# A vision tower with routed experts: logits in halves, routing earlier, blocks without POOL's drain, 101 tiles

**Trace summary.** How to read it: one execution, slowest core, us unless ns; L and a number is a source line. 1 busy time by engine, 2 the same in 40 slices (tenths; PEclk the granted TensorE clock), 3 DMA queues, 4 the chain that set the end, 5 groups by cost and what they waited for, 6 DMA issues and landing times. The chain is left out here.

```text
span 1941.8 us, 50714 instructions
## 1 busy us (share of the span) xinstructions
PE 1726.4 (89%) x14292; PEld 1406.8 (72%) x14293; DVE 1220.2 (63%) x3850; ACT 835.6 (43%) x1918; POOL 973.9 (50%) x1555
## 2 busy tenths in 40 slices
PE   5779999899899989989989998999838999999997
PEld 4557676676667767666767766676618999999996
DVE  2337777768676777767767776777754444444542
ACT  1245555555555555545554555555502222222221
POOL 5334555454554545555454555545114555555553
PEclk9789999999999999999999999999858999999999
DMA  4453434344443444444343444434201111111111
GB/s 131 102 130 99 116 92 112 98 100 119 86 112 92 105 100 105 117 95 106 96 111 85 108 118 88 114 70 111 59 21 36 45 43 43 43 41 43 44 43 29
DMA packets 170211, 165.53 MB, mean 85 GB/s; under 512 B 122246, under 2 KB 139122, under 8 KB 169850
## 3 DMA queue, kind: packets, MB, share of 16 engines
q1 hardware_dynamic: 153466, 142.33, 29.8%
q0 software_dynamic: 13440, 19.84, 3.6%
q10 hardware_dynamic: 3072, 0.61, 0.2%
HBM read 113.53 MB, written 48.92 MB: 84 GB/s over the span
## 5 line engine op out<-in xcount | busy, mean ns | idle before, releaser
L1007 DVE TENSOR_REDUCE nmax<-s_bank 98x2 f32<-98x392 f32 x768 | 418.4, 562 | 330.3 <-PE s_bank L667 320.6
L869 ACT ACTIVATE prob<-st_bank 98x392 f32<-98x392 f32 x768 | 373.9, 494 | 286.0 <-PE st_bank L685 278.6
L667 PE MATMUL s_bank<-kst,qst 96*98 96x196 bf16 x1536 | 274.9, 262 | 60.1 <-DVE nmax L1007 53.6
L667 PEld LDWEIGHTS s_bank<-kst,qst 96*98 96x98 bf16 x1536 | 162.6, 127 | 170.7 <-DVE nmax L1007 108.6
L685 PE MATMUL st_bank<-qst,kst 98*98 98x196 bf16 x1536 | 264.9, 255 | 14.5 <-ACT prob L869 8.3
L1148 POOL TENSOR_TENSOR qkT<-qkT,part 96x448 f32<-96x448 f32 x112 | 115.7, 1033 | 232.6 <-ACT part L778 232.3
L1430 ACT ACTIVATE hT<-h_bank 128x768 f32<-128x768 f32 x102 | 82.7, 811 | 342.5 <-PE h_bank L1388 335.8
L1396 PE MATMUL y_bank<-x_sb,hT 128*128 x1224 | 216.0, 326 | 0.6 <-DVE y L1501 0.6
L588 PE MATMUL work<-wqk_sb,hnT 96*112 96x384 f32 x448 | 176.4, 517 | 41.7 <-ACT hnT L778 41.5
L1396 PEld LDWEIGHTS y_bank<-x_sb,hT 128*128 128x128 f32 x1224 | 196.5, 190 | 1.1 <-issue 0.9
L685 PEld LDWEIGHTS st_bank<-qst,kst 98*98 98x98 bf16 x1536 | 159.6, 127 | 42.5 <-issue 21.0
(11 more groups left out here) (128 smaller groups left out, 3026.6 us busy)
## 6 DMA issues: line engine op xcount, KB each, us to landing
x_sb<-xT_dram SPq DMA_DIRECT2D x112, 336.0 KB, 3.4
parts<-part SPq DMA_DIRECT2D x384, 73.5 KB, 3.1
qst<-parts SPq DMA_DIRECT2D x384, 73.5 KB, 2.3
kst<-parts SPq DMA_DIRECT2D x384, 73.5 KB, 2.3
token_rows<-h SPq DMA_DIRECT2D x16, 594.1 KB, 4.7
x_sb<-w_dram SPq DMA_DIRECT2D x1, 2304.0 KB, 10.8
qst<-nT ACTq DMA_DIRECT2D x128, 4.6 KB
expert_lists<-tok_now,place_i POOLq DMA_INDIRECT x112
```

Source lines behind the costliest of these rows:

```text
L667: mm = pe.matmul(s_bank[hd % S_BANKS][0:QC, k * TOK:(k + 1) * TOK], qst[0:SK, f, s, k * QC:(k + 1) * QC], kst[0:SK, f, s, :], start=True, ...
L869: act.activation(prob[:, prob_of(i, slot), :, :], st_bank[slot % 2][0:QC, 0:2 * TOK].rearrange("p (k t) -> p k t", k=2), ACT.Exp, scale=fl ...
L1007: dve.tensor_reduce(nmax[:, :, stack_of(hd)], s_bank[hd % S_BANKS][0:QC, 0:2 * TOK].rearrange("p (k t) -> p k t", k=2), AX.X, ALU.max, neg ...
```

**Old kernel.**

| | us |
|---|---|
| median of 3 runs | 1941.94 (1940.18 to 1948.16) |
| profiled execution, its time | 1944.3 |
| its span | 1941.8 |
| TensorE busy in the span | 1726.4 (89%) |
| VectorE busy | 1220.2 (63%) |
| POOL busy | 973.9 (50%) |
| ScalarE busy | 835.6 (43%) |

**Reference program.**

```python
h = patches @ W.T + b                                  # 64 x 196 x 768 -> 192
n = layernorm(h)
q, k, v = n @ wq.T + bq, n @ wk.T + bk, n @ wv.T + bv  # 12 heads of 16, partial rope on q and k
h = h + softmax(q * 16 ** -0.5 @ k.T) @ v @ wo.T + bo
n = layernorm(h)
top = argmax(n @ Wg + bg)                              # one of 4 experts
h = h + (gelu(n @ W1[top] + b1[top]) @ W2[top] + b2[top])
```

**Change tried.** The logits are taken from the raw rows with centred gate weights (each weight row has its mean taken off once at the start), and are multiplied by the reciprocal deviation at the routing; each tile's four dot products are two jobs of two. The second norm's aggregation moves from the residual's job to slot 0 of the next step. The transposes of the normed rows, the V products, ScalarE's reads of the output bank, the routing and the list writes get other slots. Both blocks end without POOL's drain. The tile table is made by VectorE in the first block, ahead of the shift of the expert weights. There are 101 expert tiles.

```diff
-NFT = 102
+NFT = 101
-MAKE = (dict(patchA=0, patchB=2, badd=2, bn=2, aggr=2, norm=4, trH=6, qk=7, trQ=10, mid=11, low=11),
-        dict(patchA=4, patchB=4, badd=4, bn=4, aggr=4, norm=6, trH=9, qk=10, trQ=14, mid=14, low=16))
-V_SLOTS = (7, 8, 10, 10)
+MAKE = (dict(patchA=0, patchB=2, badd=2, bn=2, aggr=2, norm=4, trH=5, qk=7, trQ=10, mid=11, low=11),
+        dict(patchA=4, patchB=4, badd=4, bn=4, aggr=4, norm=6, trH=8, qk=10, trQ=14, mid=15, low=16))
+V_SLOTS = (8, 9, 10, 11)
...
-D_SLOTS = ((1, 8), (1, 8), (10,), (1, 8))
-ROUTE = ((2, "hot", 0), (2, "route", 4), (2, "place", 5))
-LISTS = (0, 0, 4, 4, 7, 7, 11)
+D_SLOTS = ((1, 5, 8, 9), (1, 5, 8, 9), (8, 9), (1, 5, 8, 9))
+ROUTE = ((1, "hot", 10), (2, "route", 0), (2, "place", 1))
+LISTS = ((2, 5), (2, 6), (3, 5), (3, 5), (3, 6), (3, 11), (3, 11))
...
-        parts["d"] = [(slot, "D", t) for slot, t in zip(D_SLOTS[step], D_TILES[step])]
+        parts["d"] = [(0, "moments2", D_TILES[step])]
+        parts["d"] += [(slot, "D", (t, half)) for slot, (t, half) in zip(
+            D_SLOTS[step], itertools.product(D_TILES[step], range(2)))]
...
-            block = ctx.enter_context(nc.Block())
+            block = ctx.enter_context(nc.Block(no_gpsimd_drain=True))
...
-                            if slot == 6:
+                            if slot == 7:
                                 read_o(image, 0, None if start_up else bd.bank(i, "trO", 1))
-                            if slot == 10:
+                            if slot == 11:
                                 read_o(image, 1)
...
-                def logits(bd, i, t):
+                def logits(bd, i, t, half):
...
-                    dve.wait_ge(rstd2_made, T + 1)
-
-                    wait(dve, logit_made, T)
-                    chain(dve.tensor_scalar(hn2[:, :], h2[:, par, t, 0:E], h2[:, par, t, E:E + 1],
-                                            h2[:, par, t, E + 1:E + 2], ALU.subtract, ALU.mult), hn2_made, T + 1)
-                    for e in range(NE):
-                        ins = dve.tensor_tensor_reduce(junk[:, e, :], hn2[:, :], wg_sb[:, e, :], 1.0, 0.0, ALU.mult,
-                                                       ALU.add, logit[:, e, t:t + 1])
+
+                    wait(dve, logit_made, 2 * T + half)
+                    for e in range(2 * half, 2 * half + 2):
+                        ins = dve.tensor_tensor_reduce(junk[:, e, :], h2[:, par, t, 0:E], wg_sb[:, e, :], 1.0, 0.0,
+                                                       ALU.mult, ALU.add, logit[:, e, t:t + 1])
                     ins.then_inc(logit_made, 1)
...
+                    step(dve.tensor_tensor(logit[:, :, :], logit[:, :, :], over_experts(h2[:, par, :, E + 1]),
+                                           ALU.mult))
...
                 all_bodies(dve, run)
+                tile_table()
                 dve.wait_ge(w1_loaded, 16 * 8)
...
-        block = whole.enter_context(nc.Block())
+        block = whole.enter_context(nc.Block(no_gpsimd_drain=True))
```

More of the change, by code:

```diff
@@ L28 @@
+import itertools
 from contextlib import ExitStack
@@ L106, in jobs_of @@
         parts["route"] = [(slot, job, 0) for s, job, slot in ROUTE if s == step]
-        if step == 3:
-            parts["list"] = [(slot, "list", t) for t, slot in enumerate(LISTS)]
+        parts["list"] = [(slot, "list", t) for t, (s, slot) in enumerate(LISTS) if s == step]
     if make_next:
@@ L139, in body_jobs @@
     if kind == "tail":
-        return [jobs_of(0, False, (True, True, False), False), jobs_of(1, False, (False, True, False), False),
+        return [jobs_of(0, False, (True, True, False), False), jobs_of(1, False, (False, True, True), False),
                 jobs_of(2, False, (False, False, True), False),
@@ L285, in build @@
         w1_loaded = sem("w1_loaded")
+        table_step = sem("table_step")
+        table_made = sem("table_made")
         pick_step = sem("pick_step")
@@ L350, in build @@
             stats2 = s1("stats2", [TP, 2, 6])
-            hn2 = s1("hn2", [TP, E])
+            wg_mean = s1("wg_mean", [TP, NE])
+            count_i = s1("count_i", [1, 3, NE], I32)
+            tiles_of = s1("tiles_of", [1, NE])
+            tiles_f = s1("tiles_f", [1, 2, NE])
+            past = s1("past", [1, 3, NFT])
+            te = s1("te", [1, 3, NFT])
             shift_rows = s1("shift_rows", [4 * NE, HID])
@@ L401, in build @@
             rstd2_made = sem("rstd2_made")
-            hn2_made = sem("hn2_made")
+            wg_step = sem("wg_step")
             logit_made = sem("logit_made")
@@ L411, in build @@
             PARTS_INC = 16 * 2 * 3
-            HOT_STEPS, ROUTE_STEPS = 6, 11
-            block = ctx.enter_context(nc.Block())
+            HOT_STEPS, ROUTE_STEPS = 7, 12
+            block = ctx.enter_context(nc.Block(no_gpsimd_drain=True))
             @block.sync
@@ L932, in residual, with moments2 @@
                         dve.bn_stats(stats2[:, t % 2, :], h2[:, par, t, 0:E]).then_inc(stats2_made, 1)
+                def moments2(bd, i, tiles):
+                    group, par, _ = bd.finished(i, "D")
                     for t in tiles:
@@ L957, in hot_experts @@
                 def hot_experts(bd, i):
-                    group, _, _ = bd.finished(i, "route")
+                    group, par, _ = bd.finished(i, "route")
                     n = [0]
@@ L963, in step @@
                         chain(ins, route_step, group * ROUTE_STEPS + n[0])
-                    dve.wait_ge(logit_made, group * NT + NT)
+                    dve.wait_ge(logit_made, 2 * (group * NT + NT))
+                    dve.wait_ge(rstd2_made, group * NT + NT)
+                    step(dve.tensor_tensor(logit[:, :, :], logit[:, :, :], over_experts(h2[:, par, :, E + 1]),
+                                           ALU.mult))
                     step(dve.tensor_tensor(logit[:, :, :], logit[:, :, :], over_tiles(bg_sb[:, :]), ALU.add))
@@ L1036, in do_jobs @@
                         elif job == "D":
-                            logits(bd, i, arg)
+                            logits(bd, i, *arg)
+                        elif job == "moments2":
+                            moments2(bd, i, arg)
                         elif job == "hot":
@@ L1075, in _ @@
                 dve.tensor_copy(identb[:, :], ident[:, :]).then_inc(consts_set, 1)
+                chain(dve.tensor_reduce(wg_mean[:, :], wg_sb[:, :, :], AX.X, ALU.add), wg_step, 1)
+                chain(dve.tensor_scalar(wg_mean[:, :], wg_mean[:, :], 1.0 / E, None, ALU.mult), wg_step, 2)
+                chain(dve.tensor_tensor(wg_sb[:, :, :], wg_sb[:, :, :],
+                                        wg_mean[:, :].unsqueeze(2).to_broadcast([TP, NE, E]), ALU.subtract), wg_step, 3)
                 for c in range(2):
@@ L1094, in _, with tile_table, step @@
                 dve.memset(onT[KC:KC + 1, :, :], 1.0).then_inc(consts_set, 1)
+                def tile_table():
+                    n = [0]
+                    def step(ins):
+                        n[0] += 1
+                        ins.then_inc(table_step, 1)
+                        dve.wait_ge(table_step, n[0])
+                    step(dve.tensor_tensor(tiles_f[:, 0, :], places[0:1, :], base_sb[0:1, :], ALU.subtract))
+                    step(dve.tensor_scalar(count_i[:, 0, :], tiles_f[:, 0, :], float(FT - 1), None, ALU.add))
+                    step(dve.tensor_scalar(count_i[:, 1, :], count_i[:, 0, :], 7, None, ALU.arith_shift_right))
+                    step(dve.tensor_copy(tiles_of[:, :], count_i[:, 1, :]))
+                    step(dve.tensor_copy(tiles_f[:, 1, 0:1], tiles_of[:, 0:1]))
+                    for e in range(1, 3):
+                        step(dve.tensor_tensor(tiles_f[:, 1, e:e + 1], tiles_f[:, 1, e - 1:e], tiles_of[:, e:e + 1], ALU.add))
+                    for e in range(3):
+                        step(dve.tensor_scalar(past[:, e, :], tvec[:, :], tiles_f[:, 1, e:e + 1], None, ALU.is_ge))
+                    step(dve.tensor_tensor(te[:, 0, :], past[:, 0, :], past[:, 1, :], ALU.add))
+                    step(dve.tensor_tensor(te[:, 0, :], te[:, 0, :], past[:, 2, :], ALU.add))
+                    step(dve.tensor_copy(tile_expert[:, :], te[:, 0, :]))
+                    for e in range(3):
+                        step(dve.tensor_scalar(past[:, e, :], past[:, e, :], tiles_of[:, e:e + 1], None, ALU.mult))
+                    step(dve.tensor_tensor(te[:, 1, :], past[:, 0, :], past[:, 1, :], ALU.add))
+                    step(dve.tensor_tensor(te[:, 1, :], te[:, 1, :], past[:, 2, :], ALU.add))
+                    step(dve.tensor_tensor(te[:, 2, :], tvec[:, :], te[:, 1, :], ALU.subtract))
+                    step(dve.tensor_scalar(te[:, 2, :], te[:, 2, :], float(FT), None, ALU.mult))
+                    step(dve.tensor_scalar(te[:, 0, :], te[:, 0, :], float(CAP), None, ALU.mult))
+                    step(dve.tensor_tensor(te[:, 2, :], te[:, 2, :], te[:, 0, :], ALU.add))
```

(12 more changed lines are left out.)

**Forecast.** TensorE was taken to set the pace until about 1390 us. Savings of 36 (image stage) + 8 (between stages) + 4 (end) + 4 (one tile) = 52 us gave 1890 us, 1862 to 1918 in 8 of 10 cases.

**After the run.** Faster: a run takes 4.8% less time than it did.

| | before | after |
|---|---|---|
| median, us | 1944.68 (4 runs) | 1851.05 (4 runs, 1844.79 to 1860.07) |
| ratio after to before | | 0.9518, 95% interval 0.949 to 0.9547 |
| profiled execution, its time | 1944.3 | 1860.07 |
| its span | 1941.8 | 1857.8 |
| TensorE / VectorE / POOL busy | 1726.4 / 1220.2 / 973.9 | 1694.7 / 1157.2 / 983.4 |

The changed kernel is 93.6 us faster by the medians; its profiled execution is the slowest of its four, so the two traces account for 84.0 us. I cut each span at events that both traces have: the first and the last transposed scores (the image stage lies between them), the first transpose of the expert stage, the last scatter.

A forecast was written before the change was run, and what follows sets the result against it.

The forecast's parts named there:

- The copies of the transposed rows: Image stage: transposing rows one slot earlier gives ScalarE's copy two slots, working on 46 us of TensorE's waits.
- a bit over a third, 36 us: Image stage: the part expected back of 102 us of TensorE's waits for row maxima and copies of transposed rows.
- The logits: Image stage: dropping the normalised copy (497 ns a tile) and pairing dot products works on 56 us of row-maxima waits.
- Between the blocks: Between the two stages: POOL's drain, an estimated 6 us of 9.4, plus some 2 us of logits in the tail.
- The tail: End of the first block: some 2 us saved on logits, counted in the 8 us between the stages.
- The end: After the last scatter: 9.4 us pass, of which an estimated 4 us go.
- One tile fewer: Expert stage: one expert tile fewer saves one period, 4.4 us, the distance of two results.
- The way to the slower side: Image stage: earlier transposes find rows not made, 0.7 us at 112 tiles, 78 us, giving 2004 us; slower had 0.02.

**Why the prediction was right on the side and wrong on the size.**

The main cause of the measured outcome: in the image stage (from the first to the last transposed scores), which lost 67.2 of the 84.0 us that the traces account for, TensorE no longer stops for ScalarE's copies of the transposed rows (103 waits, 47.3 us, before; none after), and far less came in their place: 17.5 us for the normed rows themselves and 15.3 us more for POOL. It takes two moves together: the transposes of the normed rows a slot earlier, and the routing and its list writes out of their way. With the transposes' slots alone on the kernel before, the time was the same (1942.81 us, ratio 1.0): 29 longer waits, 39.0 us for the normed rows and the routing's places, stood in place of the 103, and an estimated 29.0 us went to the lower clock. With the routing's and lists' slots beside them it was 1903.39 us, 43.1 us faster, and the stage 45.2 us shorter than before. In the changed kernel, putting the transposes back cost 43.5 us and putting routing and lists back cost 63.9 us. (The routing's slots alone on the kernel before were not run; with all of the change but the transposes' slots, the stage is 28.9 us shorter than before. The V products and the second tile's middle part moved with the transposes in every run and were not tried apart.)

Point by point:

- **The copies of the transposed rows** were forecast to stop holding TensorE for some of 46 us. They stopped altogether: 40.3 us of waits at the query/key product and 7.0 us at the V products before, none after. That part was right. What was missing is its condition. The forecast did not weigh the routing's and the lists' new slots at all, and the transposes' slots alone, which the sum relied on, bring nothing: TensorE then waits 18.8 us for the routing's places and 20.2 us for normed rows, and its clock costs 29.0 us more.
- **The step that failed is "a bit over a third, 36 us"**, the share of TensorE's named waits that was to be the whole gain of the image stage. The stage fell by 67.2 us. Its idle time fell by 36.4 us, from 129.6 to 93.3; that this meets the forecast is luck, as the third was worked out from no row, and it is in the main what is left of 47.3 us for the copies and 22.6 us for row maxima after new waits of 17.5 and 15.3 us. The other 30.8 us came from TensorE's busy time for the same 10138 matmuls, 1190.0 to 1159.2 us, on which the forecast had no term: it took a wait's row for its whole price.
- **What a wait cost beside its row.** Two things add to it. One is the clock. Its cost is estimated here as each stretch's length times one minus the granted clock, summed. With the list writes alone put back, the image stage grew by 27.2 us, and this cost by as much, while the idle time grew by 3.8 us. The 30.8 us are not the clock's, as its cost rose with the change, from 40.5 to 47.0 us. The other is the break in the stream. Without the clock cost, busy time fell by 37.3 us while the named waits (the profile's rows of TensorE's waits, counted over the stage) fell from 276 to 138, which makes an estimated 0.27 us for each. The experiments' traces lie near the same line: busy time less clock cost is 1108 us in the kernel with the fewest waits, 121 (list writes put back), 1112 with 138 (the changed kernel), 1122 with 171 (the kernel before with both moves), 1131 with 183 (with the transposes' slots alone), 1141 with 221 (transposes put back) and 1150 with 276 (before); the four others, with 131 to 145 waits, have 1110 to 1116. No run adds or takes away waits and nothing else, so this is argued and not shown. The Trainium skill says under "Tensor Engine Instruction" of "Perfetto Trace Analysis" that the profiler estimates the end of a matmul rather than observing it. This case's traces fit that: 30.8 us of what the stops cost stood under "busy", for the same matmuls. Under "Step-by-step: what each phase is for" of "TensorE: Matmul & The Clock Gate" the Trainium skill says that a matmul by itself cannot hide the array's emptying, while one in a stream does; no run here measures that alone.
- **The logits.** The halves and the dropped copy were forecast to cut the waits for row maxima. Those fell by 22.6 us, and with the transposes' and routing's moves alone they had not (54.6 us). Yet none of the parts that were put back is needed by itself: logits in one piece cost 2.5 us, a pass like the copy added to VectorE 5.8 us, the reads of the output bank a slot earlier 4.2 us, all within the 15 us over which the changed kernel's own runs scatter. Together with the later aggregation and the copy's wait for POOL's square root, which no run put back, they are what is left when transposes and routing are counted, 22.0 us of the stage. How they share it stays open.
- **Between the blocks** 8 us were forecast and 11.8 came. The forecast said that the table's move only pushes the weight shifts back and that the drain, at an estimated 6 us, is the whole saving but for the tail. With the drain put back into the changed kernel, 3.5 us passed after the last shift instead of 0.4, so the drain is worth 3.1 us there; the table's 5.7 us were saved with the drain as well, since table and shifts then run in the 11.1 us that pass after POOL's last list write anyway, and beside the writes ahead of it. Taken in the other order, which was not run, the forecast's reading may hold, as table and shifts stand one behind the other on VectorE. The tail, from the last scores to the last places, took 17.2 instead of 20.8 us, where 2 us had been forecast.
- **The end**: 4 us forecast for the drain, 7.8 came; with the drain put back the last scatter stood 9.1 us before the end, against 1.5 us.
- **One tile fewer**: 4.4 us forecast, 2.7 came up to the last scatter. TensorE's busy time in the stage fell by 4.2 us, from 466.77 to 462.56, so the work is gone and some 1.5 us of new idle time stand against it.
- **The way to the slower side** named a real wait: transposes that come before their rows, put at 0.7 us for each of 112 tiles, a price from no row. It is in the trace, but 15 times at 1.2 us, 17.5 us in all.

The terms outside the image stage were 16 us and came to 22.3; the stage was forecast at 36 and came to 67.2. The rest, to the medians' 93.6 us, lies between executions: the profiled one was 9 us above its kernel's median.

**What to carry to other kernels.**

Here one engine runs through a fixed list and others feed it, and the earlier transposes paid only where nothing else that needed the same bank, or held up their rows, stood around the same slot; try such moves in pairs before dropping one as useless. Price a stall of TensorE at more than its idle row: look at the granted clock in the microseconds behind it and at the busy time for the same count of matmuls. A drain at a block's end is as dear as what does not run beside it: 3.1 us here where weight shifts ran on, 7.6 us where nothing did.

**What the runs showed of the hardware that was not expected.**

- After a stretch of 4 us in which TensorE was busy for 1.33 us, its granted clock was 0.50 (the 1.2 GHz level) for the next 8 us, though it was then busy throughout. The longest wait in that stretch was 2.34 us; 8 us at half clock cost an estimated 4 us, more than the wait.
- A list write on POOL takes 0.94 us and is followed by 0.30 us in which the profile shows no cause, so two of them take 2.3 us of POOL's queue; with the list writes alone put back, a square root behind two of them and a split began 1.4 us after its input was there.
- With POOL's drain the second block's first transfer came 11.1 to 11.4 us after the end of POOL's last list write, in the four kernels that had it, and the program's end 7.6 us later than without it (9.1 against 1.5 us after the last scatter).
